# Graph attention with two hops: a new head for the first two batches

## The edit

The first two batches' x are no longer loaded in narrow rows and turned by VectorE. The copy in long rows (`x_res`), which the residual needs anyway, comes first, and TensorE turns it into the banks of the first hop (`turn_natural`), from which ScalarE and VectorE split it. `aw` and `bv` come as one row each and are spread over the partitions by a product with ones, in place of a broadcast load. The spread of si and `features_a` of the first batch follow `features_b`; the second x is turned ahead of the last tile of `features_a`. The first hop of the first batch is then made source tile by source tile for three target tiles, each after one tile of `features_b` of the second batch; the fourth target tile follows the second spread. VectorE makes all four alphas of the first batch and rounds three of them; GpSimd makes the low parts. The warm-ups go from 26 products in one row to 7, 4 and 5 around this work.

```diff
-WARM_UPS = 26
+WARM_UPS = (7, 4, 5)
...
-            load_x(batch(0))
+            load_res(FIRST)
             for c, k in enumerate((2, 1)):
                 sp.dma_start(w_raw[:, :, c * D:(c + 1) * D], wk_d[k]).then_inc(wa_loaded, 16)
-            load_a(batch(0))
-            load_x(batch(1))
-            load_res(batch(0))
-            load_a(batch(1))
-            load_res(batch(1))
+            load_a(FIRST)
+            load_res(SECOND)
+            load_x(THIRD)
+            load_a(SECOND)
+            load_x(batch(3))
+            sp.wait_ge(adj_turned, NT)
+            load_a(THIRD)
             sp.wait_ge(xt_turned, DT)
-            load_x(batch(2))
...
+            load_x(batch(4))
...
+            def turn_natural(n):
+                pe.wait_ge(res_loaded[n.slot], 16 * NQ)
+                after(pe, xt_split, DT * n.at)
+                for dt in range(DT):
+                    for t in range(NT):
+                        mm = pe.transpose(natural_bank(dt)[:, t * P:(t + 1) * P], x_res[:, n.slot, t, dt::DT],
+                                          ident[:, :])
+                    mm.then_inc(natural_turned, 1)
...
+            def begin_hop1():
+                for j in range(NT):
+                    features_b(SECOND, j)
+                    for t in range(HOP_BANKS):
+                        hop1(FIRST, t, (j,))
+                spread_si(SECOND)
+                for t in range(HOP_BANKS, NT):
+                    hop1(FIRST, t)
...
-            warm_up(WARM_UPS)
+            warm_up(WARM_UPS[0])
+            spread_aw()
+            warm_up(WARM_UPS[1])
+            pe.wait_ge(ident_made, 1)
+            turn_natural(FIRST)
             sum_bias()
-            pe.wait_ge(w0_split, 1)
+            warm_up(WARM_UPS[2])
             pe.wait_ge(folded_split, 1)
             for t in range(NT):
                 features_b(FIRST, t)
-            pe.wait_ge(ident_made, 1)
+            spread_si(FIRST)
             pe.wait_ge(wa_split, 1)
-            spread_si(FIRST)
-            for t in range(NT):
+            for t in range(NT - 1):
                 features_a(FIRST, t)
-            for t in range(NT):
-                features_b(SECOND, t)
+            turn_natural(SECOND)
+            features_a(FIRST, NT - 1)
             pe.wait_ge(ones_made, 1)
+            begin_hop1()
...
+            act.dma_start(aw_sb[:, :], aw.rearrange("e o -> o e")).then_inc(aw_loaded, 16)
             act.dma_start(wv_sb[:, :, :], wv_d).then_inc(wv_loaded, 16)
-            act.dma_start(aw_row[:, :, :].rearrange("p m e -> p (m e)"),
-                          aw.rearrange("e o -> (o e)").partition_broadcast(P)).then_inc(aw_loaded, 16)
...
-            turn_x(FIRST, 0)
-            turn_x(FIRST, 1)
             dve.wait_ge(wv_loaded, 16)
-            dve.wait_ge(aw_loaded, 16)
+            dve.wait_ge(aw_kept, 1)
...
-            turn_x(SECOND, 0)
-            turn_x(SECOND, 1)
-
-            dve.wait_ge(bv_loaded, 16)
+            dve.wait_ge(bv_kept, 1)
...
             for j in range(NT):
                 turn_adj(FIRST, j)
-            low_x(SECOND, 0)
-            low_x(SECOND, 1)
-            low_g2(FIRST, 0)
-            make_alpha(FIRST, 0)
-            low_g2(FIRST, 1)
-            make_alpha(FIRST, 1)
-            low_g2(FIRST, 2)
+                make_alpha(FIRST, j)
+                if j < NT - 1:
+                    high_alpha(FIRST, j)
+                if j:
+                    low_g2(FIRST, j - 1)
+                if j == NT - 2:
+                    low_x(SECOND, 0)
+                    low_x(SECOND, 1)
             low_g2(FIRST, 3)
             turn_x(THIRD, 0)
             turn_x(THIRD, 1)
```

More of the change, by code:

```diff
@@ L48, in gnn_resnorm @@
     EARLY = NT // 2
-    POOL_ALPHAS = NT // 2
+    LATE_ALPHAS = NT // 2
     HOP_BANKS = 3
@@ L52, in gnn_resnorm @@
     FEAT_TILES = 2 * NT
-    DVE_ALPHAS = NT - POOL_ALPHAS
+    EARLY_ALPHAS = NT - LATE_ALPHAS
     assert N == 4 * P and D == 2 * P and HOPS == 3 and B % 2 == 0
@@ L84, in gnn_resnorm @@
         wv_sb = sb("wv_sb", [P, DT, D])
+        aw_sb = sb("aw_sb", [1, 2 * D])
         aw_row = sb("aw_row", [P, 2, D])
+        bv_sb = sb("bv_sb", [1, D])
         bv_row = sb("bv_row", [P, D])
@@ L140, in gnn_resnorm @@
         bias_ones_made = sem("bias_ones_made")
+        aw_spread = sem("aw_spread")
+        aw_kept = sem("aw_kept")
         bias_summed = sem("bias_summed")
         bias_sum_kept = sem("bias_sum_kept")
+        bv_kept = sem("bv_kept")
         bias_dots_made = sem("bias_dots_made")
@@ L150, in gnn_resnorm @@
         wa_split = sem("wa_split")
+        natural_turned = sem("natural_turned")
         x_loaded = [sem(f"x_loaded{s}") for s in range(2)]
@@ L169, in gnn_resnorm @@
         expo_done = sem("expo_done")
-        dve_alpha_made = sem("dve_alpha_made")
-        pool_alpha_made = sem("pool_alpha_made")
+        early_alpha_made = sem("early_alpha_made")
+        late_alpha_made = sem("late_alpha_made")
         alpha_high_made = sem("alpha_high_made")
@@ L199, in gnn_resnorm, with natural_bank @@
         wv_d = Wv.rearrange("(p t) e -> p t e", t=DT)
-        bias_ps = hop_ps[:, 0, 0:D]
+        bias_ps = hop_ps[:, 2, 0:D]
+        bv_ps = hop_ps[:, 2, D:2 * D]
+        aw_ps = si_ps[:, :]
+        warm_ps = feat_ps[:, NT - 1, :]
+        def natural_bank(dt):
+            return hop_ps[:, dt, :]
         def hop1_bank(b, t):
@@ L227, in alphas_made @@
         def alphas_made(engine, n, j):
-            if j < DVE_ALPHAS:
-                after(engine, dve_alpha_made, DVE_ALPHAS * n.at + j + 1)
+            if j < EARLY_ALPHAS:
+                after(engine, early_alpha_made, EARLY_ALPHAS * n.at + j + 1)
             else:
-                after(engine, pool_alpha_made, POOL_ALPHAS * n.at + j - DVE_ALPHAS + 1)
+                after(engine, late_alpha_made, LATE_ALPHAS * n.at + j - EARLY_ALPHAS + 1)
         def before_of(n):
@@ L259, in next_x @@
             def next_x(b):
-                sp.wait_ge(xt_turned, DT * (b.at + 4))
+                sp.wait_ge(xt_turned, DT * (b.at + 2))
                 load_x(batch(b.at + 5))
@@ L277, in store @@
                     sp.dma_start(out_d[b.at, q], y[q * Q:(q + 1) * Q, b.slot]).then_inc(stored[b.slot], 16)
-            load_x(batch(0))
+            load_res(FIRST)
             for c, k in enumerate((2, 1)):
                 sp.dma_start(w_raw[:, :, c * D:(c + 1) * D], wk_d[k]).then_inc(wa_loaded, 16)
-            load_a(batch(0))
-            load_x(batch(1))
-            load_res(batch(0))
-            load_a(batch(1))
-            load_res(batch(1))
-            sp.wait_ge(xt_turned, DT)
-            load_x(batch(2))
[L290 to L294, removed]
+            load_a(FIRST)
[5 more added lines that the diff above has]
+            load_a(THIRD)
+            sp.wait_ge(xt_turned, DT)
+            load_x(batch(4))
             for b in range(B):
@@ L323, in split_product @@
                         pe.wait_ge(xt_split, DT * n.at + dt + 1)
+                        if n == FIRST and c0 == WA:
+                            pe.wait_ge(w0_split, dt + 1)
                     xh = xt_high[:, n.slot, dt, t * P:(t + 1) * P]
@@ L348, in spread_si, with hop1 @@
                 mm.then_inc(si_spread, 1)
-            def hop1(b, t):
-                if t == 0:
+            def hop1(b, t, sources=range(NT)):
+                if t == 0 and b != FIRST:
                     pe.wait_ge(feat_out, g2_left(b, NT - 1))
@@ L355, in hop1 @@
                 ps = hop1_bank(b, t)
-                for j in range(NT):
+                for j in sources:
                     if t == 0:
@@ L363, in hop1 @@
                     mm = pe.matmul(ps[:, 0:D + 2], al, g2_high[:, j, :], start=False, stop=(j == NT - 1))
-                mm.then_inc(hop1_done, 1)
+                if NT - 1 in sources:
+                    mm.then_inc(hop1_done, 1)
             def hop2(b, t, sources=range(NT)):
@@ L382, in hop2, with spread_aw @@
                     mm.then_inc(hop2_done, 1)
+            def spread_aw():
+                pe.wait_ge(bias_ones_made, 1)
+                pe.wait_ge(aw_loaded, 16)
+                pe.matmul(aw_ps, ones[0:1, :], aw_sb[:, :], start=True, stop=True).then_inc(aw_spread, 1)
             def sum_bias():
-                pe.wait_ge(bias_ones_made, 1)
                 pe.wait_ge(bk_loaded, 16)
-                pe.matmul(bias_ps, ones[:, :], bk_rows[:, :], start=True, stop=True).then_inc(bias_summed, 1)
+                pe.matmul(bias_ps, ones[:, :], bk_rows[:, :], start=True, stop=True)
+                pe.wait_ge(bv_loaded, 16)
+                pe.matmul(bv_ps, ones[0:1, :], bv_sb[:, :], start=True, stop=True).then_inc(bias_summed, 1)
             def warm_up(products):
@@ L395, in warm_up @@
                 for _ in range(products):
-                    pe.matmul(hop_ps[:, 1, :], warm[:, 0:P], warm[:, :], start=True, stop=True)
-            def iteration(b, n=None, m=None):
[L399 to L404, removed]
```

(68 more changed lines are left out.)

## What the kernel has to compute

```python
Xw = X @ Wv + bv
sj = Xw @ aw[:d, 0]
si = Xw @ aw[d:, 0]
e = leaky_relu(sj[:, None, :] + si[:, :, None] + ab[0], negative_slope=0.2)
alpha_matrix = A * exp(e)
transition = alpha_matrix / (sum(alpha_matrix, axis=-1, keepdims=True) + 1e-12)
H, Xk = 0, X
for k in range(3):
    H = H + Xk @ Wk[k] + bk[k]
    Xk = einsum('bij,bjd->bid', transition, Xk)
out = layernorm(X + relu(H))
```

## The kernel as it stood

| | before |
|---|---|
| time, median of 3 | 368.69 us |
| profiled execution: its own time, its span | 369.27 us, 367.5 us |
| TensorE busy | 342.9 us (93% of the span) |
| VectorE, ScalarE, GpSimd busy | 266.7, 252.8, 248.3 us |
| TensorE busy in 0 to 10, 10 to 20, 20 to 30, 30 to 40, 40 to 50 us | 8.68, 4.04, 4.87, 8.77, 8.79 us |
| granted clock in the same stretches | 1.00, 0.69, 0.67, 0.95, 0.66 |
| TensorE busy and granted clock in 50 to 70 us | 20.00 us, 1.00 |

### Profiler output for the unedited kernel

The page is one execution under the profiler, slowest core; times in us unless marked ns, Lnnn a source line. Parts: engine busy times, 40 slices in busy tenths (PEclk is TensorE's granted clock), DMA queues, the critical chain, the costliest instruction groups (busy, mean ns, idle before and its releaser), DMA issues.

```text
span 367.5 us, 6919 instructions
## 1 busy us (share of the span) xinstructions
PE 342.9 (93%) x2396; PEld 321.2 (87%) x2396; DVE 266.7 (73%) x675; ACT 252.8 (69%) x603; POOL 248.3 (68%) x282
## 2 busy tenths in 40 slices
PE   8349799999999999999999999999999999999990
PEld 6248689999998989999998989899999989898990
DVE  0556467879696887878796968778796969676782
ACT  1318466778686868788686868787886868678731
POOL 3302849686877868696877778696868778665721
PEclk9768789999999999999999999999999999999997
DMA  8999946494949576683949485674846464031222
GB/s 176 191 193 192 150 92 82 106 130 112 171 117 156 120 128 114 134 134 112 140 114 172 116 144 118 129 130 118 128 117 101 114 116 115 2 80 36 54 60 60
DMA packets 87508, 43.85 MB, mean 119 GB/s; under 512 B 37262, under 2 KB 87185, under 8 KB 87473
## 3 DMA queue, kind: packets, MB, share of 16 engines
q1 hardware_dynamic: 86688, 42.48, 61.1%
q10 hardware_dynamic: 704, 0.79, 1.0%
q0 software_dynamic: 80, 0.13, 0.2%
HBM read 35.00 MB, written 8.39 MB: 118 GB/s over the span
## 4 chain that ended last, share of the span: by engine, by line
PE 86%; SPq 4%; DVE 3%; POOL 2%; DMA 2%; ACT 1%; issue 0%; POOLq 0%; DVEq 0%
PE feat_ps L328 12%; PE feat_ps L326 12%; PE feat_ps L327 12%; PE hop_ps L361 9%; PE hop_ps L363 8%; PE hop_ps L362 8%; PE hop_ps L376 8%; PE hop_ps L380 8%; PE hop_ps L377 8%; PE si_ps L346 2%; SPq L249 2%; SPq L253 2%; DMA x_blk<-in_x_dram 2%; POOL alpha_low L781 1%; POOL alpha L776 1%; SPq L282 1%
## 5 line engine op out<-in xcount | busy, mean ns | idle before, releaser
L781 POOL TENSOR_TENSOR alpha_low<-alpha,alpha_high 128x512 fp32r<-128x512 f32 x64 | 84.3, 1339 | 19.5 <-ACT alpha_high L465 19.5
L326 PE MATMUL feat_ps<-w_high,xt_high 128*128 128x258 f32 (+1 forms) x256 | 88.7, 346 | 6.0 <-DVE w_low L720 6.0
L328 PE MATMUL feat_ps<-w_high,xt_low 128*128 128x258 f32 (+1 forms) x256 | 88.4, 345 | 0.0
L327 PE MATMUL feat_ps<-w_low,xt_high 128*128 128x258 f32 (+1 forms) x256 | 88.2, 345 | 0.0
L361 PE MATMUL hop_ps<-g_high,alpha_high 128*128 128x258 f32 x256 | 75.4, 294 | 2.4 <-POOL alpha_low L781 2.4
L363 PE MATMUL hop_ps<-g_high,alpha_low 128*128 128x258 f32 x256 | 73.4, 287 | 0.0
L362 PE MATMUL hop_ps<-g_low,alpha_high 128*128 128x256 f32 x256 | 73.0, 285 | 0.0
L465 ACT CAST alpha_high<-alpha 128x512 fp32r<-128x512 f32 x64 | 40.4, 634 | 46.0 <-DVE alpha L598 45.0
L590 DVE TENSOR_TENSOR g_low<-feat_ps,g_high 128x256 fp32r<-128x256 f32 x64 | 27.2, 425 | 56.9 <-ACT xw L448 56.9
L376 PE MATMUL hop_ps<-g_high,alpha_high 128*128 128x256 f32 x240 | 67.3, 280 | 0.0
L377 PE MATMUL hop_ps<-g_high,alpha_low 128*128 128x256 f32 x240 | 67.1, 280 | 0.0
(11 more groups left out here) (77 smaller groups left out, 699.6 us busy)
## 6 DMA issues: line engine op xcount, KB each, us to landing
a_blk<-in_adj_dram SPq DMA_DIRECT2D x64, 256.0 KB, 5.3
x_blk<-in_x_dram SPq DMA_DIRECT2D x64, 128.0 KB, 4.5
x_res<-in_x_dram SPq DMA_DIRECT2D x64, 128.0 KB, 2.7
out_dram<-y SPq DMA_DIRECT2D x60, 128.0 KB, 2.2
w_raw<-in_L_gnn_Wk_dram SPq DMA_DIRECT2D x2, 256.0 KB, 9.5
wv_sb<-in_L_gnn_Wv_dram ACTq DMA_DIRECT2D x1, 256.0 KB, 3.7
aw_row<-in_L_gnn_aw_dram ACTq DMA_DIRECT2D x1, 256.0 KB, 5.6
w_raw<-in_L_gnn_Wk_dram ACTq DMA_DIRECT2D x1, 256.0 KB, 7.0
```

What stands on the lines that cost most here:

```text
L326: pe.matmul(ps, xh, w_high[:, dt, c0:c1], start=(dt == 0), stop=False)
L327: pe.matmul(ps, xh, w_low[:, dt, c0:c1], start=False, stop=False)
L328: mm = pe.matmul(ps, xl, w_high[:, dt, c0:c1], start=False, stop=(dt == DT - 1))
L781: pool.tensor_tensor(alpha_low[:, n.slot, j, :], alpha[:, j, :], alpha_high[:, n.slot, j, :].bitcast(F32), ALU.subtract).then_inc(alpha_sp ...
```

## Expected

The steady part was taken as bound by TensorE, so only the head could gain: 5.5 us to the first product plus 7.8 us from there to the second batch's wide features, 13.3 us, giving 355.4 us (349.5 to 361.5).

## Timing with the edit

Faster: a run takes 2.5% less time than it did.

The changed kernel takes 359.21 us (median of 4 runs, 357.58 to 359.68) against 368.32 us before (4 runs); the ratio is 0.9752, with a 95% interval of 0.972 to 0.9783. Faster, by 9.1 us; 13.3 us were forecast. The profiled execution took 359.44 us with a span of 357.6 us; before, 369.27 us and 367.5 us, so the spans differ by 9.9 us. The profiled execution before was about 1 us slower than the median of its kernel, so gains read from the traces come out up to 1 us larger than those of the medians.

What follows compares the result with a forecast made beforehand.

Steps and rivals of the forecast that it cites:

- TensorE's moment of the second batch's wide features comes off the end one for one: TensorE has no gap from these products on, at 49.77 us before; bringing them forward should shorten the kernel equally.
- The first hop overlaps the making of alpha: In the head, the first batch's hop was to run while its alphas are made; part of 7.8 us gained.
- First product near 11 us, 5.5 us gained: At the kernel's start, TensorE's first product was to come near 11 us in place of 16.75 us, gaining 5.5 us.
- turning, rounding and subtracting: Ahead of the first product, preparing the loaded first x was to take some 3 us.
- 7 of 14.8 us stay lost: Between first product and second batch's wide features, 14.8 us went to waits and slow clock; 7 would stay, 7.8 be gained.
- 18.2 us of work: TensorE's products and spreads within the 33.0 us from first product to the second batch's wide features, before the change.
- VectorE's row of transposes, alphas and remainders: Between first spread and last alpha, VectorE has some 10 us of work, which the short features don't fill.
- the slow clock after gaps: In the head, TensorE would still start at the slow clock after its gaps; part of the 7 us left lost.
- the loading of the first x: In the head, x_res issued by about 2.7 us should land near 8 us; the narrow x landed at 11.13 us.
- The feared stall on the narrow third x: Ahead of the second spread, this late load stalls the head, eating all gain and 2 us more: about 371 us; slower 0.04.

## Afterwards

### Why the prediction was right in kind and too high in size

The forecast was 355.4 us with a range of 349.5 to 361.5 us; the measured 359.21 us lies in the range, 3.8 us above the forecast.

**The main cause.** The kernel is 9.1 us faster (359.21 against 368.32 us) because the first batch's spread of si no longer waits. TensorE reached it at 26.74 us before the change and at 17.46 us after: 9.3 of the 11.7 us by which the head became shorter. Of these 9.3, 3.4 come from an earlier first product (16.75 to 13.37 us) and 5.9 from the way from there to the spread (10.0 to 4.1 us). Of the 5.9, 4.6 are TensorE's wait at the spread (5.13 us before, 0.52 after) and 1.3 are the 24 products ahead of it (4.9 us before, 3.6 after), fewer of which ran at the slow level of the clock (0.21 us each in place of 0.12). So the larger part was a wait by order: VectorE stood in front of the load of the second x, which landed at 22.65 us, and the bias and the additions that the spread needs were queued behind it. Moving the second x's transposes and roundings later in the old kernel, with every load as it was, made the spread 4.4 us earlier and the kernel 364.05 us: 4.3 us faster, about half of the whole gain by one move. What brought the first product forward was not tried alone. The traces show VectorE making the four dot products of Wv with `aw`, which the first product needs, at 12.36 to 15.25 us before, behind the transposes of a first x that landed at 11.13 us, and at 6.41 to 8.24 us after; the old load of `aw`, issued at 1.20 us, took 5.6 us. With narrow x turned behind these four, and the rest as changed, the first product came at 12.91 us. This looks like a second wait by order, but no run moved the four alone.

**"TensorE's moment of the second batch's wide features comes off the end one for one": this step failed.** That moment moved by 11.7 us (49.77 to 38.05 us), but the span only by 9.9 us. The stretch from there to the third batch's wide features lasts 22.23 us in place of 20.37 us, with a wait of 1.64 us at the third spread for VectorE's additions. The cause is the new order of the first hop. By source tiles, three target tiles grow side by side, the second spread stands behind 36 hop products at 35.54 us, and the first tile is read by VectorE at 35.62 us. Put back to target tile by target tile, with all else as changed, the spread comes at 32.66 us, the first tile is read at 32.86 us, the wait is gone and the kernel takes 356.69 us. With the source order kept, but the second batch's features all ahead of the hop and the spread behind its second source tile, 1.9 us earlier, VectorE's first read stayed at 35.67 us, a wait of 1.09 us stayed, and the kernel took 358.59 us. So the order makes two things late, the spread and the first tile, and an early spread alone gives back 0.6 of the 2.5 us. VectorE and ScalarE then work through the four tiles in a fixed row, one every 1.38 us (reads at 35.62, 37.00, 38.38 and 39.76 us), and had not caught up when TensorE needed the third batch's additions.

**"The first hop overlaps the making of alpha": right in form, worth nothing.** The second batch's features come ahead of the hop in each step, and they wait for the low part of the second x until 26.61 us. VectorE makes that part behind the first three alphas, so most of alpha is there before the hop may start. With target order the wide features came 0.65 us earlier, not later.

**"First product near 11 us, 5.5 us gained": mis-sized; 13.37 us and 3.4 us.** The data were in time: turning began at 7.38 us, turning, rounding and subtracting took 3.1 us (to 10.49 us) as forecast, and the last operand of the first product was done at 10.90 us (10.50 plus 0.40). But TensorE still had the two bias sums to end, at 11.1 us, and then five warm-up products, to 13.37 us. Without these five the first product came 2.35 us earlier than in an execution of the changed kernel that began turning at the same 8.48 us, but the spread only 0.7 us earlier. The median was 357.14 us with an interval that overlaps that of the changed kernel; what the five cost in time is open between 0.7 and 2 us.

**"7 of 14.8 us stay lost": right, for the reasons given.** From first product to wide features pass 24.7 us after (13.37 to 38.05 us) against 33.0 us before: 8.3 us gained, 7.8 forecast. Against the forecast's 18.2 us of work, 6.5 us were still lost. One reason given was that VectorE's row of transposes, alphas and remainders outlasts the products beside it: it is busy for 9.79 of the 10 us from 20 to 30 us, and TensorE waits for it 1.94 us at 26.61 us, 0.52 us at the first spread and 0.38 us later. The other was the slow clock after gaps: from 26.61 to 30 us, behind the wait of 1.94 us, the granted clock was 0.74; 15 products from 28.35 to 31.57 us took 0.21 us each in place of 0.12, which costs 1.4 us, and slow products among the first 24 cost 0.7 us. TensorE's own turning of the second x, 0.9 us, was not in the sum. Together these make 5.8 of the 6.5 us. So the sum was 3.4 + 8.3 − 1.9 = 9.8 us of span, where 5.5 + 7.8 = 13.3 us was written.

**The long rows and TensorE's turning** are worth 3.1 us (362.33 us with narrow x turned by VectorE and the loads on the sync queue in their old order, the rest as changed). Not through the loading of the first x, as the prediction had it: the narrow x was there by 9.32 us with no wait for it, and the first product came at 12.91 us. The gain is that VectorE is spared work in its full stretch: from the first spread to the second batch's features passed 11.05 us with narrow x and 9.15 us without, about half of the difference by the pair of transposes and half by subtractions that took 2.25 us in place of 1.28. That the narrow x landed at 11.13 us before the change and by 9.32 us here fits the dropped broadcast loads; they were not put back alone, so this stays an inference.

**The feared stall on the narrow third x** did not come: VectorE turned it at 28.99 us with no wait for its load.

### What to carry to other kernels

In a head, look for an instruction that waits for a late load and stands in an engine's program ahead of work that needs no part of it; moving it was the cheapest gain here, 4.3 us. A lead won at one engine counts only if the others can hand over in the same rhythm at the seam: accumulating several tiles side by side finished the first of them 2.8 us later here, put the next spread 2.9 us later, and the engines that take the tiles one by one started late. Follow the lead from landmark to landmark up to the steady part, and count it there.

### What was not expected of the hardware

The same changed kernel ran its head at different speeds in two profiled executions. The two products that spread `aw` and the four warm-ups behind them, first execution, then second:

```profile
4.50 1.12 PE L410 MATMUL si_ps<-aw_sb,ones 1*128 1x512 f32 x2
5.55 1.21 PE L425 MATMUL feat_ps<-warm 128*128 128x512 f32 x4
```

```profile
4.60 2.07 PE L410 MATMUL si_ps<-aw_sb,ones 1*128 1x512 f32 x2
6.61 2.07 PE L425 MATMUL feat_ps<-warm 128*128 128x512 f32 x4
```

So x was turned from 7.38 us in the one and from 8.48 us in the other, and the spans were 357.6 and 358.8 us: the whole difference between these two executions arises here. The same products took nearly twice as long in the second, as between the clock's two levels (2.4 and 1.2 GHz); ahead of them TensorE had run seven warm-ups since 1.32 us in both. The Trainium skill says in "TensorE: Matmul & The Clock Gate", section "What's actually happening", that how many of the first products run slow varies from run to run of one kernel. The traces agree, with a shift of 1.1 us. The column of granted clocks does not show it: for 0 to 10 us it reads 0.89 in the first execution and 1.00 in the second, and 1.00 for 10 to 20 us of the second, though its first products of 258 columns took 0.42 us each and the later ones 0.28 us. Here the durations, and not that column, tell the level.

VectorE seems to have waited for GpSimd in some heads. An addition of one element a partition, on which the bias and so the first spread depend, took 0.16 us in both traces of the changed kernel. In the four variants of it (target order, narrow x, no third warm-ups, early spread) it took 2.20 to 2.29 us: each time it began while GpSimd's subtraction of the split weights ran, and ended with it; no run took GpSimd's instruction away. With target order, GpSimd's line and VectorE's:

```profile
13.28 2.39 POOL L906 TENSOR_TENSOR w_low<-w_raw,w_high 128x1024 fp32r<-128x1024 f32 x1 [0.20 <-ACT w_high L584]
13.41 2.28 DVE L781 TENSOR_TENSOR dots<-dots 128x1 f32<-128x1 f32 x1
```

There, and with the early spread, TensorE waited 1.41 and 1.69 us at the first spread. That ate the lead of 0.7 and 0.5 us which their first products had over the changed kernel, and so these heads met the changed kernel's within 0.1 us by chance.
